# Moving key scores behind values and output in the even steps of an attention pipeline

### What does this kernel compute?

```python
q_latent = _layernorm(hidden_states @ q_a_w.T, q_a_ln_w, q_a_ln_b)
kv_mixed = hidden_states @ kv_a_w.T
kv_latent, k_rope = kv_mixed[..., :KV_LORA], kv_mixed[..., KV_LORA:]
...
q = jnp.concatenate([q_nope, q_rope], axis=-1)
k = jnp.concatenate([k_nope, jnp.broadcast_to(k_rope, ...)], axis=-1)
scores = jnp.einsum('bqhd,bkhd->bhqk', q, k) * scale
probs = jax.nn.softmax(scores, axis=-1)
attn = jnp.einsum('bhqk,bkhd->bqhd', probs, v)
return attn.reshape(B, S, N_HEADS * D_V) @ o_w.T
```

```python
gate_w = spline_reconstruct(gate_cp, INTER, HIDDEN)   # also up_w, down_w
inter = jax.nn.silu(gate) * up
return jnp.einsum('bsi,hi->bsh', inter, down_w)
```

### Which lines change?

On TensorE, key scores of even steps (0 < n < 60) move from behind the query to behind values and output, where those of odd steps and of the last four steps already stand. Turns of units move from ahead of key scores to the end of the step. On ScalarE, the exponentials of even steps move behind the splits of latents and the copy of the sums. Row scores stay where they were, one step ahead.

```diff
--- before.py
+++ after.py
@@ -495,9 +495,6 @@
                     key_scores(n, 1)
                 if n + LEAD < LAST:
                     query(t, s + LEAD)
-                if 0 < n < LAST - 4 and n % 2 == 0:
-                    key_scores(n, 0)
-                    key_scores(n, 1)
                 if n == PAIRS // 2 + 2:
                     join_output(3)
                 if s == 2 and 1 <= b < NB - 1:
@@ -508,10 +505,7 @@
                     values(n // 2 - 1)
                 if n % 2 == 0 and 0 <= (n - 6) // 2:
                     output((n - 6) // 2)
-                if n < LAST:
-                    for u in units_at(n):
-                        turn_unit(u)
-                if 0 < n < LAST and (n % 2 == 1 or n >= LAST - 4):
+                if 0 < n < LAST:
                     key_scores(n, 0)
                     key_scores(n, 1)
                 if n == 3:
@@ -532,8 +526,8 @@
                     latents(t, 2, 1)
                 if n == LAST:
                     turn_mx(Step(0, 0), 0)
-                    for u in units_at(n):
-                        turn_unit(u)
+                for u in units_at(n):
+                    turn_unit(u)
 
 
             def turn_mx(t, gc):
@@ -818,16 +812,13 @@
                 for m in taps:
                     if n % 2 == 0 and s > 0:
                         tap_products(t, m)
-                if 0 < n < LAST - 4 and n % 2 == 0:
-                    exps(n, 0)
-                    exps(n, 1)
                 if s == 2 and 1 <= b < NB - 1:
                     split_q(t, 1)
                 if s == 4 and b + 2 < NB:
                     split_x(t, 2)
                 if n % 2 == 0 and 0 <= n // 2 - 1 < GROUPS:
                     u_copy(n // 2 - 1)
-                if 0 < n < LAST and (n % 2 == 1 or n >= LAST - 4):
+                if 0 < n < LAST:
                     exps(n, 0)
                     exps(n, 1)
                 for m in taps:
```

### Where does the old version spend its time?

One profiled execution on the slowest core, in us unless ns is written; L12 is line 12 of the kernel. 1 busy time (PEld: TensorE's weight loads), 2 busy tenths in 40 slices (PEclk: granted clock), 3 DMA queues, 4 the chain that ended last, 5 costly groups with the idle time before them and its releaser, 6 DMA issues.

```text
span 747.7 us, 12623 instructions
## 1 busy us (share of the span) xinstructions
PE 725.5 (97%) x4260; PEld 597.8 (80%) x4260; DVE 479.8 (64%) x840; ACT 366.4 (49%) x698; POOL 279.1 (37%) x248
## 2 busy tenths in 40 slices
PE   9798999999999999999989999999999999999997
PEld 8766778777867777777658888888888888888886
DVE  4777788879787877777957353534766653535333
ACT  3547586676748667576754232323233333323221
POOL 7685666786776767576722000000000000000000
PEclk9999999999999999999999999999999999999999
DMA  9543233342423323333221000000000000000000
GB/s 269 179 108 98 67 82 93 73 107 61 102 72 80 95 72 77 75 83 77 65 51 61 11 1 1 0 0 1 1 1 0 1 1 1 29 0 28 1 28 29
DMA packets 57080, 40.80 MB, mean 55 GB/s; under 512 B 33216, under 2 KB 46400, under 8 KB 56896
## 3 DMA queue, kind: packets, MB, share of 16 engines
q1 hardware_dynamic: 43584, 25.00, 13.8%
q10 hardware_dynamic: 13440, 15.09, 6.5%
HBM read 26.16 MB, written 2.23 MB: 38 GB/s over the span
## 4 chain that ended last, share of the span: by engine, by line
PE 92%; DVE 4%; issue 2%; ACT 1%; POOL 1%; SPq 0%; DMA 0%; ACTq 0%; POOLq 0%; DVEq 0%
PE ps L83 21%; PE ps L84 21%; PE ps L85 21%; PE ps L464 8%; PE ps L447 7%; PE ps L419 4%; PE ps L300 3%; PE ps L407 2%; PE ps L406 2%; PE ps L306 2%; PE ps L349 1%; DVE xnm L1141 1%; DVE Qt L1025 1%; DVE negmax L1006 0%; PE ps L317 0%
## 5 line engine op out<-in xcount | busy, mean ns | idle before, releaser
L1157 DVE SCALAR_TENSOR_TENSOR htmp<-ps,silu 128x512 f32<-128x512 f32 x64 | 44.3, 692 | 134.3 <-PE ps L85 123.9
L1366 POOL TENSOR_TENSOR mrstd<-mvare,half 128x4 f32<-128x4 f32 x12 | 16.4, 1369 | 261.1 <-DVE mvare L1134 261.1
L647 ACT ACTIVATE H_hi<-htmp 128x512 fp32r<-128x512 f32 x80 | 50.7, 633 | 127.2 <-DVE htmp L1157 127.2
L1006 DVE TENSOR_REDUCE negmax<-ps 128x4 fp32r<-128x1024 f32 x64 | 77.8, 1216 | 34.6 <-PE ps L419 34.3
L863 ACT ACTIVATE silu<-ps 128x512 f32<-128x512 f32 x80 | 47.9, 599 | 100.6 <-PE ps L85 100.6
L1276 POOL TENSOR_TENSOR Qt<-Qt,turned 128x512 f32<-128x512 f32 x64 | 84.3, 1317 | 33.8 <-issue 21.7
L1327 POOL TENSOR_TENSOR rows_s<-rows_s,sprod 128x768 f32<-128x768 f32 x40 | 75.5, 1887 | 25.0 <-DMA turned<-Qt 12.8
L698 ACT ACTIVATE E<-ps 128x512 f32<-128x512 f32 x128 | 73.6, 593 | 20.5 <-PE ps L85 13.4
L1025 DVE TENSOR_TENSOR Qt<-ps,cs_s 64x1024 f32<-64x1024 f32 x63 | 77.4, 1228 | 2.9 <-PE ps L407 1.0
L85 PE MATMUL ps<-Wd_hi,H_lo 128*128 128x256 f32 x256 | 72.4, 283 | 0.0
L84 PE MATMUL ps<-Wd_lo,H_hi 128*128 128x256 f32 x256 | 72.4, 283 | 0.0
(11 more groups left out here) (168 smaller groups left out, 1856.5 us busy)
## 6 DMA issues: line engine op xcount, KB each, us to landing
rB<-rdram SPq DMA_DIRECT2D x64, 128.0 KB, 3.0
turned<-Qt SPq DMA_DIRECT2D x126, 64.0 KB, 2.0
basis_s<-in_basis ACTq DMA_DIRECT2D x42, 128.0 KB, 2.3
Wn<-rows_s ACTq DMA_DIRECT2D x24, 128.0 KB, 2.1
QT_hi<-negmax SPq DMA_DIRECT2D x128, 1.0 KB, 2.0
wo_s<-in_wo ACTq DMA_DIRECT2D x4, 512.0 KB, 4.1
out_x<-X SPq DMA_DIRECT2D x4, 512.0 KB, 3.0
wqb_s<-in_wqb SPq DMA_DIRECT2D x2, 768.0 KB, 8.0
```

What stands on the lines that cost most here:

```text
L647: return act.activation(dst, src, ACT.Copy, **kw)
L1006: dve.tensor_reduce(negmax[:, n % 2, :, :], ps[:, 0:2, :].rearrange("p i (j k) -> p i j k", k=SEQ), AX.X, ALU.max, negate=True).then_inc(m ...
```

### How long did it take before?

| what | before |
|---|---|
| time, median of 3 runs | 749.8 us (749.35 to 749.86) |
| the profiled execution: time, span | 749.52 us, 747.7 us |
| TensorE (PE) busy | 725.5 us, 97% of the span |
| VectorE (DVE) busy | 479.8 us, 64% |
| ScalarE (ACT) busy | 366.4 us, 49% |
| GpSimd (POOL) busy | 279.1 us, 37% |
| granted TensorE clock | 0.999 of full speed |

### Did it help?

The kernel needs nearly the same time, 0.41% more.

The changed kernel takes 752.24 us (median; 751.64 to 753.28 in 6 runs) against 749.58 us of the kernel before on the same chip (747.63 to 750.11). The ratio is 1.0041, 95% interval 1.0027 to 1.0056: it is slower by 2.7 us.

The account below looks back on a forecast made before the run. TensorE, 97% busy, was taken to bound the attention stretch, so only its idle gaps counted: -4.2 - 3.7 - 0.5 + 5.7 = -2.7 us, giving 747.1 us, range 744.6 to 750.4.

Parts of the forecast that it names:

- What goes, at the end: At the end, waits of unit turns (3.1 us) and values (1.1 us) are covered by the other's matmuls: minus 3.7 us.
- What goes, at the start: Near the start of the kernel, other idle time of TensorE may give 0.5 us.
- What goes, the gaps called issue: Even steps, key scores: gaps of 0.7 to 1.4 us, read as waiting for the maxima's row by DMA, go: minus 4.2.
- What comes: Third step of a batch: the query latents' turn waits 0.95 us for kT_lo, in six batches: plus 5.7 us.
- The outputs' inputs are ready: Output matmuls, once values move ahead: their inputs are ready, so no wait was added to the sum.
- The work of the engines does not alter: Whole attention stretch: nothing in the change alters any engine's work, so the sum is that of TensorE's idle gaps.

### Why was the prediction wrong?

The forecast was 747.1 us, a gain of 2.7; measured was a loss of 2.7. The main cause of the measured outcome is one step that the sum left out. In step 4 (n = 4, the fifth step of batch 0), batch 2's normalised input is turned right behind the query once key scores no longer stand between them. TensorE waits 2.06 us for it, and its granted clock falls to 0.50 for 6.8 us: the step takes 13.45 us, not 8.81. With that step alone set back to its old order the kernel took 747.5 us, 4.7 less than the 752.24 of the change (4.2 less with the runs of before beside each taken off), and was faster than before (ratio 0.9979).

- *What goes, at the end: key scores and unit turns cover each other's waits, -3.7 us.* Right, a little large. The waits for `Wg_lo` (3.1 us) went and those for exponentials fell by 0.9, but two gaps called issue, 1.0 us together, came in steps 61 and 62, so the stretch lost 3.0 us. With the units alone moved it lost 3.1 us and the whole 2.4.
- *What goes, at the start, -0.5 us.* Right: steps 0 to 3 took 0.71 us less.
- *What goes, the gaps called issue, -4.2 us, read as the wait for the row of maxima.* Right in cause, and in the size that this trace gives. The row's DMA is late at times: of the 118 issues before (60 to 420 us), from issue to landing,

```profile
DMA to landing us min/median/max: 1.9/2.0/3.7
```

  The median is 2.0 us, which agrees with the fixed cost of about 2 us that the Trainium skill, "DMA: Bandwidth & Descriptors", section "Anatomy of one DMA — SWDGE (gpsimd) path", gives for a DMA; its figure was fitted on DMAs issued from GpSimd, these are issued by SyncE. Each of the four gaps has a late one before it: 3.4, 3.7, 3.2 and 3.0 us where the later of its two rows is issued at 213.7, 257.5, 279.6 and 302.7 us. If it is the late one, it lands at 217.1, 261.2, 282.8 and 305.7 us, and key scores start at 217.15, 261.24, 282.88 and 305.82 us. Three of the four stand in a batch's first step, as the prediction says, and one in a fifth step. Behind values and output all four are gone. How much such gaps cost is not the same in each trace. In the three traces with the batches in their old order they are 4.2 us, 3.8 us in the same four steps (units alone moved), and 1.0 us in one step (step 4 alone changed), and steps 5 to 59 take 296.22, 296.57 and 293.65 us. So the term is worth 1.0 to 4.2 us, and its average stays open.
- *What comes: the turn of the query latents waits 0.95 us for `kT_lo` in six batches, +5.7 us.* Right in place and cause, a little large: 0.8 us each, 4.7 us together, and 4.4 to 4.7 us came back in steps 5 to 59 when those six steps were set back.
- *The outputs' inputs are ready, priced at nothing.* Wrong: in the first step of six batches the output now comes up about 0.35 us before GpSimd has normalised its sums, 2.1 us together. No experiment isolates this wait.
- *The step that failed: the account of what comes took one turn that stood behind key scores, that of the query latents, for all of them.* By the diff the turn of the next input `xn` comes up earlier too. In later batches it is ready long before: in batch 1 ScalarE ends it at 103.8 us and TensorE turns it at 112.73. In batch 0 ScalarE's program has it only at the end of step 3, and it ends in step 4, at 64.24 us. The waits of before, 60 to 420 us, have a row for it:

```profile
PE ps L300 <- ACT xn L655: 0.7, 1, 0.7
```

  It is a wait behind 1.4 us of matmuls that were about to leave. Grown to 2.06 us, the wait and what came with it cost 1.7 us even at full clock.
- *The work of the engines does not alter, so the sum is that of idle gaps.* Also wrong: the longer gap lowered the clock, and TensorE's busy time grew by 2.7 us. With 14 idle matmuls in the gap the turn came no sooner, but the clock held 1.00, step 4 took 10.55 us and the kernel 749.32. So the clock is 2.90 of the 4.64 us by which the step grew.

With step 4 set back the kernel took 747.5 us, against 747.1 predicted. Beside its own runs of before (749.05 us) that is a gain of 1.5 us, where 2.7 was predicted: the other terms held in direction and roughly in sum, and partly by luck, because 2.1 us of waits for the sums, which the prediction left out, stand against waits for `kT_lo` that were 1.0 us shorter than forecast.

### What carries over to other kernels?

When a block of matmuls is moved, list everything that stood behind it and will now come up earlier, in each step, the first batch by itself, where inputs are made late. A wait that is already there, however short, is the place to look: it will grow by the length of what leaves. Price a longer gap on TensorE twice, as waiting and as half speed for what follows; look at the granted clock in windows of 1 us, and at the mean granted clock of every execution, since the fall need not come in each. A term read from gaps behind a DMA in one trace can be far smaller in the next; a second trace of the same order tells.

### What did the runs show of the hardware?

- Two waits of 1.22 and 2.06 us with 1.5 us of matmuls between them were enough for the clock to fall, and work at half speed went on for 6.8 us, over three times as long as the second wait. With the second gap down to 0.69 us, or to 0.40 us behind idle matmuls, it did not fall.
- The same two waits cost less in the kernel before with step 4 alone changed (12.04 us for the step, 3.4 us at half speed) than in the changed kernel (13.45 us, 6.8 us at half speed). The ten executions of the kernel with step 4 alone changed spread over 5.4 us, from 748.79 us at a mean granted clock of 0.999 to 754.22 at 0.994; those of the change with step 4 set back, all at 0.999 or 1.00, spread over 0.55 us.
- A row of 1 KB moved by DMA landed 2.0 us after its issue in the median of 118, and 3.0 to 3.7 us after it ahead of each of the four gaps in the batches of the kernel before.
